# First attention's modulation rows on another queue, its start reordered, and the norms of three stages split into interleaved steps

### What is the reference?

```python
mod = (_silu(c) @ wmod).reshape(4, 6, 1, -1)
sa, ca, ga, sb, cb, gb = (mod[:, i] for i in range(6))
ga = (2 * (ga >= 0) - 1) * jnp.maximum(jnp.abs(ga), 0.25)   # gb in the same way
h = _layernorm(x) * (1 + ca) + sa
x = x + ga * attention(h)
h = _layernorm(x) * (1 + cb) + sb
x = x + gb * feed_forward(h)
```

### Which lines change?

Four things are altered.

- The `put` and read-back of pairs 1 to 3 leave SyncE's program and are issued by ScalarE within the loop: the `put` after units 8, 10 and 26, the read-back (which waits for the `put`) after units 11, 13 and 29. SyncE goes on to the second layer's weights without them.
- Pair 1's sums move from ahead of the loop into it, in two halves after units 3 and 4. Before the loop 7 query-major tiles are made instead of 6, the look-ahead in the first units is smaller, the second turn of the maxima comes right behind unit 3's key-major product, and two copies of ScalarE move into units 0 and 1.
- `norm_tile` is cut into `summed`, `centred` and `normed`, and the parts of neighbouring tiles are interleaved in the first feed-forward norm (1) and in the second attention's norm (2); the last norm (3) keeps its order. GpSimd adds the gated bias to `x` one tile later, the last tile's once the second pair of expert tiles has been read.
- Two of TensorE's products of the first feed-forward part change order.

```diff
-BETWEEN0 = [ (3, "mx", 1), (6, "mx", 2), (9, "ms", 2),
+BETWEEN0 = [(3, "pm", 1, 0), (4, "pm", 1, 1), (6, "mx", 2), (9, "ms", 2),
             (14, "mx", 3), (22, "mx", 4), (23, "pk", 0), (25, "ms", 3),]
+ROWS_OUT0 = {8: 1, 10: 2, 26: 3}
+ROWS_TO_ALL0 = {11: 1, 13: 2, 29: 3}
...
-    add("sq0.0", "T", 2), add("sk0.0", "A", 4), add("ms1", "T"), add("sk0.1", "K0", 4), add("sq0.1", "K1", 2)
+    add("sq0.0", "T", 2), add("sk0.0", "A", 4), add("sk0.1", "K0", 4), add("sq0.1", "A", 2), add("ms1", "A")
...
 def ahead0(unit):
 
-    return min(UNITS0, 6 + 2 * (unit + 1), 13 + unit)
+    if unit <= 2:
+        return TT + STEPS + unit
+    return min(UNITS0, 2 * TT + 2 * (unit - 1), 13 + unit)
...
+        def rows_out(eng, n):
+
+            if n in GATE_PAIRS:
+                eng.wait_ge(s_gate, n // 3 + 1)
+            else:
+                drained(eng, f"ms{n}")
+            eng.dma_start(t_rows[n - 1].rearrange("(j m) -> j m", j=4), modraw[n][0:P:STRIP, :]).then_inc(ld[f"put{n}"], 16)
+
+        def rows_to_all(eng, n):
+
+            eng.wait_ge(ld[f"put{n}"], 16)
+            if n in GATE_PAIRS and n // 3:
+                eng.wait_ge(s_wog, 1)
+                eng.wait_ge(s_bg, 1)
+            dst = gate[:, :, :].rearrange("p a n -> p (a n)") if n in GATE_PAIRS else wmod[:, n % 2, 0, :]
+            eng.dma_start(dst, t_rows[n - 1].rearrange("(a n) -> a n", a=1).to_broadcast([P, 2 * D]))\
+                .then_inc(ld["gate" if n in GATE_PAIRS else f"rows{n}"], 16)
...
             load_pair(3)
-            rows_to_all(1)
             sp.dma_start(wk1[:, :, :], chunks(t["wk1"])).then_inc(ld["kvq1"], 16)
             sp.dma_start(wq1[:, :, :], chunks(t["wq1"])).then_inc(ld["kvq1"], 16)
             sp.dma_start(wv1[:, :, :], chunks(t["wv1"])).then_inc(ld["kvq1"], 16)
@@ -426,8 +432,6 @@
                 sp.dma_start(wo1[r * STRIP:(r + 1) * STRIP, :, :], t["wo1"][r * P:(r + 1) * P, :].rearrange("(g n) m -> n g m", n=STRIP))\
                     .then_inc(ld["wo1"], 16)
 
-            rows_to_all(2)
-            rows_to_all(3)
...
-            for q in range(TT):
-                deviation(1, q)
+
+            def biased(q):
+
                 if q in BY_PE:
                     drained(gp, f"y0.{q}")
-                else:
-                    gp.wait_ge(s_scaled, shifted(1, q))
                 gp.tensor_tensor(x[:, q, :], x[:, q, :], gbias[:, :], ALU.add).then_inc(s_xb, 1)
+
+            deviation(1, 0)
+            deviation(1, 1)
+            norm_done(gp, 1, 1)
+            biased(0)
+            deviation(1, 2)
+            norm_done(gp, 1, 2)
+            biased(1)
+            deviation(1, 3)
+            norm_done(gp, 1, 3)
+            biased(2)
             filled(gp, "pv0.1")
             gp.memset(strips[:, :, :, HD1:HD1 + 1], 1.0).then_inc(s_init, 1)
+            drained(gp, "ar0.1")
+            biased(3)
...
-            filled(act, "sq0.1")
-            for s in (2, 3):
-                copy(QS0[0:STACK, s, :], "sq0.1", bank("sq0.1")[0:STACK, :])
-            mod_rows(1)
...
-                between(BETWEEN0, u, {"ms": mod_rows, "mx": maxima0, "pk": lambda g: None})
+                if u == TT - 1:
+                    maxima0(1)
+                if u < 2:
+                    filled(act, "sq0.1")
+                    copy(QS0[0:STACK, 2 + u, :], "sq0.1", bank("sq0.1")[0:STACK, :])
+                between(BETWEEN0, u, {"ms": mod_rows, "mx": maxima0, "pk": lambda g: None,
+                                      "pm": lambda n, part: mod_rows(n) if part else None})
+                if u in ROWS_OUT0:
+                    rows_out(act, ROWS_OUT0[u])
+                if u in ROWS_TO_ALL0:
+                    rows_to_all(act, ROWS_TO_ALL0[u])
...
-            def norm_tile(p, q, tokens, job):
+            def summed(p, q, tokens, job):
+
+                if p == 1 and q in BY_PE:
+                    return
+                if p == 2:
+                    dve.wait_ge(s_xb, q + 1)
+                residual(tokens[:, q, :], job)
+
+            def centred(p, q, tokens, job):
 
                 src = tokens[:, q, :]
-                if p == 1 and q in BY_PE:
+                in_bank = p == 1 and q in BY_PE
+                if in_bank:
                     filled(dve, job)
                     src = bank(job)[:, :]
                 else:
-                    if p == 2:
-                        dve.wait_ge(s_xb, q + 1)
-                    residual(src, job)
                     drained(dve, job)
                 statistics(p, q, src)
                 if q == 0:
                     dve.wait_ge(ld[f"rows{PAIR_OF[p]}"], 16)
                 dve.wait_ge(s_stats, LN_AT[p] + q + 1)
-                shift, scale = (mod_row(PAIR_OF[p], k) for k in range(2))
-                in_bank = p == 1 and q in BY_PE
-                dve.scalar_tensor_tensor(out=xn[:, q, :], in0=src, scalar=mv[:, q, 0:1], in1=scale,
+                dve.scalar_tensor_tensor(out=xn[:, q, :], in0=src, scalar=mv[:, q, 0:1], in1=mod_row(PAIR_OF[p], 1),
                                          op0=ALU.subtract, op1=ALU.mult).then_inc(drain(job) if in_bank else s_scaled, 1)
-                if in_bank:
+
+            def normed(p, q, job):
+
+                if p == 1 and q in BY_PE:
                     drained(dve, job, 1)
                 else:
                     dve.wait_ge(s_scaled, shifted(p, q))
                 dve.wait_ge(s_rstd, LN_AT[p] + q + 1)
-                dve.scalar_tensor_tensor(out=xn[:, q, :], in0=xn[:, q, :], scalar=rstd[:, q:q + 1], in1=shift,
+                dve.scalar_tensor_tensor(out=xn[:, q, :], in0=xn[:, q, :], scalar=rstd[:, q:q + 1], in1=mod_row(PAIR_OF[p], 0),
                                          op0=ALU.mult, op1=ALU.add).then_inc(s_xn, 1)
...
-                if n == TT + 1:
+                if n == TT + 2:
...
-            norm_tile(1, 0, x, "y0.0")
-            norm_tile(1, 1, x, "y0.1")
+            centred(1, 0, x, "y0.0")
+            summed(1, 1, x, "y0.1")
+            normed(1, 0, "y0.0")
+            centred(1, 1, x, "y0.1")
             low(1, 0, hTL, hTR)
-            norm_tile(1, 2, x, "y0.2")
+            normed(1, 1, "y0.1")
+            centred(1, 2, x, "y0.2")
+            summed(1, 3, x, "y0.3")
+            normed(1, 2, "y0.2")
             low(1, 1, hTL, hTR)
-            norm_tile(1, 3, x, "y0.3")
+            centred(1, 3, x, "y0.3")
             low(1, 2, hTL, hTR)
+            normed(1, 3, "y0.3")
             router(0)
             low(1, 3, hTL, hTR)
             chosen(0)
             router(1)
             chosen(1)
+            summed(2, 0, x, "y1.0")
             for q in range(TT):
-                norm_tile(2, q, x, f"y1.{q}")
+                centred(2, q, x, f"y1.{q}")
+                if q < TT - 1:
+                    summed(2, q + 1, x, f"y1.{q + 1}")
+                normed(2, q, f"y1.{q}")
...
-            mod_sums(1)
             for n in range(ahead0(-1)):
                 query_major0(n)
-                if n == 0:
+                if n == 1:
                     key_stack(0, 1)
-                elif n == 1:
+                elif n == 2:
                     query_stack0(1)
-                elif n <= 3:
-                    value_block0(n)
-            maxima_turned0(0)
+                elif n == 3:
+                    value_block0(2)
+                elif n == 5:
+                    maxima_turned0(0)
+            value_block0(3)
...
+                if u == TT - 1:
+                    maxima_turned0(1)
                 for n in range(ahead0(u - 1), ahead0(u)):
                     query_major0(n)
                 if u >= 6 and u % 2 == 0:
@@ -1282,6 +1327,7 @@
                 elif u == UNITS0 - 1:
                     values0(STEPS - 1, 1)
                 between(BETWEEN0, u, {"ms": mod_sums, "mx": maxima_turned0,
+                                      "pm": lambda n, part: mod_sum(n, (2 * part, 2 * part + 1)),
...
-            base_high0(0, (0, 1))
+            base_high0(0, (0, 1, 2, 3))
             turned(1, 1)
-            base_high0(0, (2, 3))
```

More of the change, by code:

```diff
@@ L99, in job_table @@
         add(f"e0.{n}", f"K{n % 3}")
-    add("mx0.0", "T")
+    add("mx0.0", "T"), add("mx0.1", "T")
     for _, what, *which in BETWEEN0:
@@ L103, in job_table @@
             add(f"ms{which[0]}", "T")
-        else:
+        elif what != "pm":
             add(f"{what}0.{which[0]}", "T", 2 if what == "pk" else 1)
@@ L378, in load_pair @@
                         .then_inc(ld_mod[n % 2], 16)
[L380 to L394, removed]
             for q in range(TT):
@@ L442, in _ @@
             load_pair(5)
-            rows_to_all(4)
+            rows_out(sp, 4)
+            rows_to_all(sp, 4)
             filled(sp, "q1.1")
@@ L447, in _ @@
             sp.dma_start(wA1[:, :, :], chunks(t["wA1"])).then_inc(ld["a1"], 16)
-            rows_to_all(5)
+            rows_out(sp, 5)
+            rows_to_all(sp, 5)
             for u in range(UT):
@@ L578, in _ @@
                 deviation(3, u)
```

(9 more changed lines are left out.)

### What did one profiled run look like?

One profiled execution on the slowest core, in us unless ns is written; L12 is line 12 of the kernel. 1 busy time (PEld: TensorE's weight loads), 2 busy tenths in 40 slices (PEclk: granted clock), 3 DMA queues, 4 the chain that ended last, 5 costly groups with the idle time before them and its releaser, 6 DMA issues. The chain is left out here.

```text
span 227.9 us, 3839 instructions; the slowest of 8 cores (220.0 to 227.9 us)
## 1 busy us (share of the span) xinstructions
PE 200.5 (88%) x1430; PEld 134.5 (59%) x1430; DVE 121.0 (53%) x343; ACT 92.9 (41%) x177; POOL 80.6 (35%) x110
## 2 busy tenths in 40 slices
PE   4988987999984997999899789989989899899994
PEld 4755663544431465887597677655655555557781
DVE  1612479746480068878781367555675440127642
ACT  4813474556715122110122532567646368711110
POOL 6700032000899335600230000415999910123500
PEclk9999999799996799999999958999999999999999
DMA  6997895933893540055027600019000020000002
GB/s 161 260 295 268 245 318 174 294 103 95 267 184 104 148 179 0 0 179 192 0 70 189 251 0 0 3 24 298 3 1 3 0 93 4 0 3 0 0 0 92
DMA packets 13907, 25.64 MB, mean 113 GB/s; under 512 B 2029, under 2 KB 5121, under 8 KB 13890
## 3 DMA queue, kind: packets, MB, share of 16 engines
q1 hardware_dynamic: 13602, 25.40, 36.7%
q10 hardware_dynamic: 288, 0.01, 0.1%
HBM read 24.34 MB, written 0.54 MB: 109 GB/s over the span
## 5 line engine op out<-in xcount | busy, mean ns | idle before, releaser
L771 ACT ACTIVATE PR<-K 128x512 f32<-128x512 f32 (+2 forms) x48 | 24.3, 526 | 14.5 <-PE K L1504 14.2
L899 DVE TENSOR_REDUCE mpad<-X 128x1 f32<-128x512 f32 x32 | 20.9, 686 | 10.8 <-PE X L1181 10.8
L1481 PE MATMUL X<-KS,QS 96*128 96x512 f32 (+1 forms) x64 | 22.0, 405 | 5.0 <-DVE mpad L1027 4.2
L685 ACT ACTIVATE PR<-K 128x512 f32<-128x512 f32 x32 | 18.2, 596 | 9.7 <-PE K L1199 9.4
L1027 DVE CUSTOM_DVE_ANT_0 war<-X,maskq 128x384 f32<-128x384 f32 (+3 forms) x32 | 15.0, 488 | 12.7 <-PE X L1481 12.6
L1199 PE MATMUL K<-QS,KS 128*128 128x512 f32 x32 | 15.8, 509 | 5.7 <-ACT PR L685 3.9
L1502 PE MATMUL K<-QS,KS 128*128 128x512 f32 (+2 forms) x48 | 18.8, 415 | 0.0
L1027 DVE CUSTOM_DVE_ANT_0 wqk<-X,maskq 128x512 f32<-128x512 f32 (+3 forms) x32 | 15.0, 489 | 6.4 <-PE X L1481 6.2
L1481 PEld LDWEIGHTS X<-KS,QS 96*128 96x128 f32 x64 | 11.8, 211 | 8.8 <-DVE mpad L1027 7.6
L481 POOL TENSOR_TENSOR vareps<-mv,epscol 128x1 f32<-128x1 f32 x14 | 2.7, 190 | 38.1 <-DVE mv L806 38.1
L1181 PE MATMUL X<-KS,QS 96*128 96x512 f32 x32 | 13.8, 453 | 0.8 <-DVE mpad L899 0.7
(11 more groups left out here) (285 smaller groups left out, 443.9 us busy)
## 6 DMA issues: line engine op xcount, KB each, us to landing
wmod<-in_wmod SPq DMA_DIRECT2D x10, 1024.0 KB, 11.2
wmod<-in_wmod SPq DMA_DIRECT2D x4, 512.0 KB, 8.6
wmod<-mod_rows SPq DMA_DIRECT2D x3, 512.0 KB, 3.7
x<-in_x SPq DMA_DIRECT2D x4, 256.0 KB, 4.2
wbase<-in_wbase SPq DMA_DIRECT2D x1, 1024.0 KB, 14.5
gate<-mod_rows SPq DMA_DIRECT2D x2, 512.0 KB, 5.5
wq<-in_wq SPq DMA_DIRECT2D x1, 1024.0 KB, 10.0
wo<-in_wo SPq DMA_DIRECT2D x4, 256.0 KB, 11.4
```

Of the source, the lines that this page charges most:

```text
L685: act.activation(pr_slots[:, u % PR_SLOTS, :], bank(f"e0.{u}")[:, :], ACT.Exp).then_inc(drain(f"e0.{u}"), 1)
L771: act.activation(PR[:, kh % 2, o:o + w], bank(f"e1.{u}")[:, 0:w], ACT.Exp, scale=HD1 ** -0.5)\
L899: dve.tensor_reduce(maxima_of(s % 2, 0)[:, qt, k:k + 1], bank(job)[:, :], AX.X, ALU.max).then_inc(drain(job), 1)
L1481: mm = pe.matmul(bank(job)[:, o:o + w], QS[0:STACK, g, pr, tq, :], KS[0:STACK, 2 * g + k, 0:w], start=True, stop=True)
```

### How long did it take before?

| what | value |
|---|---|
| time, median of 3 | 232.3 us (232.1 to 242.55) |
| the profiled execution's own time | 230.05 us |
| its span on the slowest core (core 6) | 227.9 us |
| spans of the eight cores | 220.0 to 227.9 us |
| PE, DVE, ACT, POOL busy | 200.5, 121.0, 92.9, 80.6 us |
| longest PE wait from 20 to 130 us | 3.9 us, on an exponential of ScalarE |
| mean granted TensorE clock, 60 to 70 us, 70 to 80 us | 1.00, 0.66 |
| the same, 30 to 40 us, 40 to 50 us | 0.97, 0.86 |
| read-back of a pair, 512 KB, issue to landing | 3.7 to 6.1 us |

### Did it help?

Change in run time: -2.6%.

| what | before | after |
|---|---|---|
| time, median of 4 | 232.2 us (230.54 to 242.55) | 225.81 us (225.34 to 225.89) |
| ratio, 95% interval | | 0.9744 (0.9691 to 0.9797) |
| the profiled execution's own time | 230.05 us | 225.89 us |
| its span on the slowest core | 227.9 us (core 6) | 223.8 us (core 1) |
| spans of the eight cores | 220.0 to 227.9 us | 219.5 to 223.8 us |

The kernel became 2.6% faster. The two profiled executions differ by 4.2 us. The profiled execution of before (230.05 us) was quicker than all four that were timed beside the changed kernel (230.54 us at the least), so the traces explain 4.2 of the 6.4 us.

A forecast was written before the change was run, and what follows sets the result against it. TensorE was taken to set the pace of the first attention, except in three places where it waits. Gains of 4 + 1.5 + 1.5 + 1.5 = 8.5 us gave 223.8 us, with a range of 219 to 229 us.

The forecast's parts named there:

- on ScalarE's own queue the write no longer stands behind those weights, so the wait should go: After unit 25, ScalarE's 6.26 us wait for pair 2's write goes, saving 4 us of TensorE and 1.5 us of slow clock.
- The start, 1.5 us: At the loop's start, doing pair 1's sums inside a stretch where TensorE has idle time saves 1.5 us.
- The norms, 1.5 us: First layer's output norm and second layer's first norm: interleaving hides VectorE's 0.51 us waits per tile, saving 1.5 us.
- The named way to the other side: After units 11, 13 and 29, writes of 6 us or more each cost TensorE 2 us plus slow clock, ending at 234 us.

### Why was the prediction right and where it was wrong?

The forecast was 223.8 us with a range of 219 to 229 us; the kernel took 225.81 us, against 232.2 us before. Direction and size came out right. Of its three parts one was right in size, one was less than half of what it brought at its place, and the largest did not come about in the way given; that the total came near is in part luck.

**Main cause.** The time is that of the slowest core, and the 2.6% come from two sides. The mean core became 3.0 us faster in the traces, of which the interleaved norms are 1.7 us: they save it on every core, from 29.3 to 27.6 us between the first feed-forward norm's first tile and the second layer's first value product, and with the norms alone the same 27.6 us were read on six of the eight cores. The slowest core gained more, 4.1 us in the traces and 5.2 us over all executions counted (228.8 to 223.6 us), because the spans of the eight cores drew together, from 8.9 to 4.3 us between slowest and fastest. That second side needs the writes on ScalarE's queue: with the writes moved and nothing else the spread was 4.6 us, with the new start beside them 4.1 us, but with the new start and the norms and the writes left on SyncE's queue 11.3 us. Moving them is not enough by itself: with everything changed and the loads held back until the second write had landed, it was 8.2 us, and there the third write brought a late wait of 4.6 to 6.9 us by core.

Hence the parts do not add. The moved writes alone gave 0.2% (ratio 0.9977), the start and norms without them 0.6% (0.9944), start and writes together 1.2% (0.9882), and all three 2.6%. The moved writes alone made the mean core about 3 us slower, which the narrower spread only made good. The start and norms alone were held up by a wait that the start cannot shift: with the writes on SyncE's queue, pair 2's write lands at 64 to 71 us, and ScalarE stops for it in the loop. With the new start and the writes left there, the first attention's fifth unit began 4.0 us earlier and its last at the same 71.2 us: the wait had grown from 1.4 to 7.4 us to 5.3 to 12.7 us, by core. Why the moved writes narrow the spread is shown in part only. Before, the slow clock behind this late wait reached past the loop on the five cores that had waited longest (0.85 on the slowest core, and 10.6 to 11.2 us in place of 9.4 us from the last unit to the norm). Afterwards the waits stand early in the loop, and the clock is back at 1.00 in that stretch on the slowest core.

**The step that failed: "on ScalarE's own queue the write no longer stands behind those weights, so the wait should go", 5.5 us.** It was the largest term of the sum. The write did not take much less time: 9.8 and 9.4 us from issue for the first two, against 11.4 us for pair 2's before. The change itself had put loads ahead of them, since SyncE, which no longer stops at pair 1's write, issued the second layer's loads from 37.3 us on and not from 52.3 us. Since ScalarE waits for them to issue the read-backs, the wait moved from unit 25 to units 11 and 13. On the slowest core TensorE waited 3.55 + 1.58 us for it in place of 3.88 us, and the clock dropped as before (0.62 from 50 to 60 us, where it had been 0.66 from 70 to 80 us). From unit 4 to unit 31 the loop became 4.1 us longer on the mean of the cores, not 5.5 us shorter; about 1.0 us of this is the stretch from unit 4 to unit 8, which pair 1's sums now lengthen. That traffic on the shared DMA engines does this, and not a cost of the queue, was shown by holding the weight loads back until the second write had landed: the writes were then there in time and ScalarE waited after neither unit (the kernel took 231.87 us, as the third write then met the delayed loads). The Trainium skill has the rule, on the page "DMA: Bandwidth & Descriptors", section "Issuing engines are not separate DMA queues": DMAs started by the scalar, sync or gpsimd engine run on the same 16 DMA engines and interleave. By that rule the trace agrees: a write of 4 KB took 9.8 us beside the loads, and within 2.2 us when few were left.

Yet this part is needed, and beside the other two it was worth 4.6 us, near the 5.5 us of the forecast, but through the slowest cores and not through a shorter loop on every core: with the writes given back to SyncE the kernel took 229.83 us. On the slowest core the long wait of ScalarE was then 12.7 us, and 4.6 + 2.4 us with the writes moved; the longest span of the two traces was 228.0 and 223.8 us. Over all executions counted the move changed the mean core by 0.6 us (222.2 to 221.6) and the slowest by 3.7 us (227.3 to 223.6).

**The start, 1.5 us: the right place, too small.** Unit 0 starts 2.9 us earlier and unit 4 4.8 us earlier, on the mean of the cores, and 3.8 us are left by unit 8. The forecast held the 6 us from the first to the fifth key-major product against a steady loop of "a little over 5" for the same four units. In the trace of before four units take 4.4 to 5.6 us from unit 4 to unit 12, but 4.2 us from 12 to 16 and 3.7 us from 20 to 24, so there was more to gain than that. The stretch from unit 0 to unit 4 shrank from 6.1 to 4.2 us. As the ratios show (0.9944 with the norms and without the moved writes), little of this gain reaches the time unless the writes move too.

**The norms, 1.5 us: right in size.** 1.7 us in the stretch. On the slowest core VectorE's waits for the inverse deviation, five with 2.3 us in sum between 85 and 116 us before (the forecast counted seven or eight), are gone. The time itself fell by 1.4% when the norms were added to the other two parts, 3.2 us with intervals of 0.5 to 0.7% on the ratios.

**The named way to the other side** was that ScalarE would block after units 11, 13 and 29 until its writes have landed, with 6 us or more from issue in the weight traffic, and end at 234 us. Its condition came true for two of the three (9.8 and 9.4 us), and with pair 1's sums it took back 4.1 us of the loop. It did not reach 234 us because the start had gained 4.8 us by then, and because the waits cost less than they look: with the read-backs issued later, so that the loop's last unit started 5.2 us sooner, the norm still started 1.5 us later, held by GpSimd's 18 us of work behind the gate rows and on five cores by a wait for the third write, and the ratio was 0.9823, no better than 0.9744.

**What stays open.** The traces show 4.2 us of the 6.4 us between the medians; the rest lies in executions without a trace. The division of the last 1.2 to 1.4% between norms and start is no finer than the intervals of the ratios. The new start was never measured alone. Why the mean core became about 3 us slower with the writes moved alone is not shown beyond the loop (from unit 4 to unit 31 it took 33.6 us in place of 31.8 us). Nor was it tested whether the spread narrows because the cores that finish last have their clock back, because GpSimd's later gate rows hold those that finish first, or both.

### What carries over to other kernels?

- Before an expected gain is booked, look for what in the same stretch does not move with it. Here a DMA's landing, and behind it GpSimd's chain from the gate rows, stood at fixed times; a gain ahead of them turns into a longer wait, and two changes that give 0.2% and 0.6% apart can give 2.6% together.
- When a wait leaves an engine's program, look at what it held back. Here SyncE's wait for the first small write had held the second layer's loads back by about 14 us, and the moved writes met them.
- A small transfer on another queue still meets the loads. Price it by the measured time from issue to landing in that traffic, and let the engine that issues the dependent transfer come to it late, unless something else needs the data.
- Where cores differ by several microseconds within one execution, read the suspected wait on every core. In the kernel before, the three cores with the shortest spans had waits of 1.4 to 3.4 us and the five others 5.0 to 7.4 us, and that fits a wait that sets the time.

### What was unexpected of the hardware?

A write of 4 KB to memory took 9.8 us from issue to landing while the DMA engines were 0.89 busy (40 to 50 us), though it had a queue of its own; with the loads held back the one issued at 46.14 us had landed by 47.75 us, when the load that waits for it was issued. The same landing spread by several microseconds between cores that run the same program at the same moment: in the kernel before, ScalarE's wait for it was 1.4 us on core 1 and 7.4 us on core 3.
